# A transformer layer kernel on one core: P times V moved into the PSUM ring of the scores, conditioning moved two groups ahead, a third v buffer

## The edit

- `pv`'s results take banks of ring S in place of ring F (groups 0 to 2) and ring A (group 3). In ring S the items of a group g > 0 are now: four of scores, PV of tile 0, down products 0 of group g-1, PV of tile 1, down products 1.
- In PE's order (groups 1 and 2) chunks 0 and 1 of `pv` of tile 0 now stand behind `ffn_up` 0 and chunks 2 and 3 behind `ffn_up` 1; those of tile 1 stand around the second pair of `ffn_down`. In group 3 chunks 2 and 3 of tile 0 now stand ahead of the first pair of `ffn_down`, and chunks 2 and 3 of tile 1 behind the second pair.
- `v`'s evictions rotate through three buffers `vz` in place of two.
- `cond(g+1)`, which stood at the top of group g (g = 1, 2), is now `cond(g+2)` between the last `pv` and `wo_proj` of group g (g = 0, 1), and its evictions wait for `wo_proj`'s end.
- `y_out`, `o_out`, `k_blocks` and `o_lo` are put in a matching order on ScalarE and VectorE.
- GpSimd's clearing of `pbd[:, 1]` moves from ahead of the first gathers of the conditioning weights to behind them, and the clearing of `vz` covers three buffers.

```diff
--- before.py
+++ after.py
@@ -105,7 +105,7 @@
         kr = sb("kr", [P, KC, N])
         rot = sb("rot", [P, 2, N])
         kbd = sb("kbd", [P, GT, KC, BT, HG * T])
-        vz = sb("vz", [P, GT, NH // 2, 3 * HD])
+        vz = sb("vz", [P, 3, NH // 2, 3 * HD])
         pr = sb("pr", [P, 5, NH // 2, T])
 
         pbd = sb("pbd", [P, 2, NH // 2, BT, T])
@@ -192,11 +192,17 @@
         def A(g, k):
             return "A", 8 * g + k
 
+        def S_at(g):
+            return 8 * g - 2 if g else 0
+
         def S_scores(g, i):
-            return "S", 4 * g + 2 * max(0, g - 1) + i
+            return "S", S_at(g) + i
+
+        def PVi(g, t):
+            return "S", S_at(g) + 4 + (2 if g else 1) * t
 
         def S_down(g, h):
-            return "S", 4 * min(g + 2, G) + 2 * g + h
+            return "S", S_at(g + 1) + (5 + 2 * h if g + 1 < G else h)
 
         F_AT = {}
 
@@ -212,20 +218,18 @@
             f_fill((g, "LR"), (g, "LH"), (g, "W", 0), (g, "LT"), (g, "W", 1), (g, "GTR"))
             f_fill(*((g, "UP", r, j) for r in range(2) for j in range(4)))
 
-        f_fill((0, "PV", 0), (0, "PV", 1), (0, "WO", 0), (0, "WO", 1))
-        for _g in range(1, G - 1):
-            f_ffn(_g - 1)
-            f_fill((_g, "PV", 0), (_g, "PV", 1), (_g, "WO", 0), (_g, "WO", 1))
-        f_ffn(G - 2)
-        f_fill((G - 1, "WO", 0), (G - 1, "WO", 1))
+        for _g in range(G):
+            if _g:
+                f_ffn(_g - 1)
+            f_fill((_g, "WO", 0), (_g, "WO", 1))
         f_ffn(G - 1)
 
         def Fi(*name):
             return "F", F_AT[name]
 
-        def PVi(g, t):
-
-            return A(G, t) if g == G - 1 else Fi(g, "PV", t)
+        def vz_of(g, t):
+
+            return vz[:, (GT * g + t) % 3, :, :]
 
         def prep(name, k=0):
             return Fi(name, k)
@@ -388,7 +392,6 @@
         @block.gpsimd
         def _(pool):
             pool.memset(vz[:, :, :, :], 0.0).then_inc(vz_zero, 1)
-            pool.memset(pbd[:, 1, :, :, :], 0.0).then_inc(pbd_zero, 1)
 
             def cond_rows(t):
                 pool.indirect_dma_start(out=wg[:, t, :], out_offset=None,
@@ -467,6 +470,7 @@
             cond_rows(1)
             pool.wait_ge(d_ids, 16)
             cond_seqs()
+            pool.memset(pbd[:, 1, :, :, :], 0.0).then_inc(pbd_zero, 1)
             pool.wait_ge(d_permc, 16)
             pool.wait_ge(d_w["wk"], 16)
             perm_rows()
@@ -594,7 +598,7 @@
                 for e in range(2):
                     for j in range(4):
                         last = pe.matmul(bank(it)[32 * j:32 * j + 32, P * c:P * c + P],
-                                         vz[:, t, 4 * c + j, HD * e:HD * e + 2 * HD],
+                                         vz_of(g, t)[:, 4 * c + j, HD * e:HD * e + 2 * HD],
                                          pbd[:, c // 2, HC * (c % 2) + 2 * j + e, :, :],
                                          start=(e == 0), stop=(e == 1), skip_group_check=True)
                 last.then_inc(pv_done if c < KC - 1 else s_full(it), 1)
@@ -712,9 +716,6 @@
             for g in range(G):
                 more = g + 1 < G
                 if g:
-                    if more:
-                        cond(g + 1, 0)
-                        cond(g + 1, 1)
                     scores(g, 0)
                     lora_down(g - 1)
                     experts_base(g - 1, 0)
@@ -749,31 +750,40 @@
                 elif more:
                     qk(g + 1, "wk", K_, 0)
                     ffn_up(g - 1, 0)
+                    pv(g, 0, 0)
+                    pv(g, 0, 1)
                     qk(g + 1, "wk", K_, 1)
                     ffn_up(g - 1, 1)
+                    pv(g, 0, 2)
+                    pv(g, 0, 3)
+                    v(g + 1, 0)
                     ffn_down(g - 1, 0)
                     ffn_down(g - 1, 1)
-                    v(g + 1, 0)
-                    for c in range(KC):
-                        pv(g, 0, c)
+                    v(g + 1, 1)
+                    pv(g, 1, 0)
+                    pv(g, 1, 1)
                     ffn_down(g - 1, 2)
                     ffn_down(g - 1, 3)
-                    v(g + 1, 1)
-                    for c in range(KC):
-                        pv(g, 1, c)
+                    pv(g, 1, 2)
+                    pv(g, 1, 3)
                 else:
                     ffn_up(g - 1, 0)
                     pv(g, 0, 0)
                     pv(g, 0, 1)
                     ffn_up(g - 1, 1)
+                    pv(g, 0, 2)
+                    pv(g, 0, 3)
                     ffn_down(g - 1, 0)
                     ffn_down(g - 1, 1)
-                    pv(g, 0, 2)
-                    pv(g, 0, 3)
-                    for c in range(KC):
-                        pv(g, 1, c)
+                    pv(g, 1, 0)
+                    pv(g, 1, 1)
                     ffn_down(g - 1, 2)
                     ffn_down(g - 1, 3)
+                    pv(g, 1, 2)
+                    pv(g, 1, 3)
+                if g + 2 < G:
+                    cond(g + 2, 0)
+                    cond(g + 2, 1)
                 wo_proj(g, 0)
                 wo_proj(g, 1)
                 if g == 0:
@@ -833,10 +843,10 @@
                 it = A(g, V + t)
                 if g == 0 and t == 0:
                     sc.wait_ge(vz_zero, 1)
-                if g:
-                    wait_full(sc, PVi(g - 1, t))
+                if GT * g + t >= 3:
+                    wait_full(sc, PVi(*divmod(GT * g + t - 3, GT)))
                 wait_full(sc, it)
-                dst = vz[:, t, :, :].rearrange("p q (s f) -> p q s f", f=HD)[:, :, 0:3:2, :]
+                dst = vz_of(g, t).rearrange("p q (s f) -> p q s f", f=HD)[:, :, 0:3:2, :]
                 copy(dst, bank(it)[:, :].rearrange("p (q s f) -> p q s f", s=2, f=HD)).then_inc(s_free(it), 1)
 
             def exp(g, i):
@@ -935,10 +945,6 @@
             for g in range(G):
                 more = g + 1 < G
                 if g:
-                    if more:
-                        cond_hi(g + 1, 0)
-                        cond_hi(g + 1, 1)
-                if g:
                     exp(g, 0)
                     h_out(g - 1)
                     exp(g, 1)
@@ -956,25 +962,25 @@
                     gelu(g - 1, 0)
                     probs_block(g, 0, 1)
                     gelu(g - 1, 1)
+                probs_block(g, 1, 0)
+                if more:
+                    v_out(g + 1, 0)
+                o_out(g, 0)
+                if g:
                     y_out(g - 1, 0)
-                probs_block(g, 1, 0)
-                if more and g:
-                    o_out(g, 0)
-                    v_out(g + 1, 0)
-                    y_out(g - 1, 1)
-                elif more:
-                    v_out(g + 1, 0)
-                    o_out(g, 0)
-                else:
-                    o_out(g, 0)
                 probs_block(g, 1, 1)
                 if more:
                     v_out(g + 1, 1)
+                if g:
+                    y_out(g - 1, 1)
                 o_out(g, 1)
-                if not more:
-                    y_out(g - 1, 1)
                 x1_out(g, 0)
+                if g + 2 < G:
+                    wait_full(sc, Fi(g, "WO", 1))
+                    cond_hi(g + 2, 0)
                 x1_out(g, 1)
+                if g + 2 < G:
+                    cond_hi(g + 2, 1)
             h_out(G - 1)
             gate_exp(G - 1)
             gelu_table(G - 1)
@@ -1219,10 +1225,6 @@
             turn(0, 1)
             for g in range(G):
                 more = g + 1 < G
-                if g:
-                    if more:
-                        cond_lo(g + 1, 0)
-                        cond_lo(g + 1, 1)
                 if g:
                     max_shift(g, 0)
                     max_shift(g, 1)
@@ -1273,14 +1275,21 @@
                         rope(g + 1, 2)
                     if more:
                         rope(g + 1, 3)
-                        for t in range(GT):
-                            k_blocks(g + 1, t, 0)
-                            k_blocks(g + 1, t, 2)
+                        k_blocks(g + 1, 0, 0)
+                        k_blocks(g + 1, 0, 2)
                     o_lo(g, 0)
+                    if more:
+                        k_blocks(g + 1, 1, 0)
+                        k_blocks(g + 1, 1, 2)
                     o_lo(g, 1)
-                for i in range(2):
-                    add_x(g, i)
-                    x1_lo(g, i)
+                add_x(g, 0)
+                x1_lo(g, 0)
+                add_x(g, 1)
+                if g + 2 < G:
+                    cond_lo(g + 2, 0)
+                x1_lo(g, 1)
+                if g + 2 < G:
+                    cond_lo(g + 2, 1)
             logits_out(G - 1)
             gates_top(G - 1)
             gates_out(G - 1)
```

## The computation

```python
# cond: each sequence's tokens are mixed by a 32x32 matrix that its id picks
xc   = einsum('bct,bcd->bdt', x, weights[subjects])
# attention, 32 heads of 16, causal, rotary embedding on q and k
q, k, v = proj(xc, wq), proj(xc, wk), proj(xc, wv)
attn = softmax(mask(rope(q) @ rope(k).T / sqrt(16)))
x    = x + (attn @ v) @ wo.T
# base projection + top-2 gated LoRA experts, then a blockwise FFN on permuted channels
h    = x @ W.T + 2.0 * sum_e gate_e * ((x @ A_e.T) @ B_e.T)     # gates: top 2 of x @ Wr.T + bias
t    = gelu(h[:, perm] per block @ up) @ down
x    = x + t[:, unperm]
```

## Where the time went without the edit

| | |
|---|---|
| median of 3 runs | 252.77 us (252.18 to 253.22) |
| the profiled execution's own time | 251.96 us |
| its span | 250.2 us |
| PE busy | 205.5 us, 82% |
| VectorE (DVE) busy | 147.8 us, 59% |
| ScalarE (ACT) busy | 119.0 us, 48% |
| GpSimd (POOL) busy | 120.0 us, 48% |
| mean granted TensorE clock | 0.952 of full speed |
| PE's share of the chain that ended last | 60% |

### Profiler output for the unedited kernel

How to read it: one execution, slowest core, us unless ns; L and a number is a source line. 1 busy time by engine, 2 the same in 40 slices (tenths; PEclk the granted TensorE clock), 3 DMA queues, 4 the chain that set the end, 5 groups by cost and what they waited for, 6 DMA issues and landing times.

```text
span 250.2 us, 5702 instructions
## 1 busy us (share of the span) xinstructions
PE 205.5 (82%) x2404; PEld 176.3 (70%) x2404; DVE 147.8 (59%) x309; ACT 119.0 (48%) x199; POOL 120.0 (48%) x94
## 2 busy tenths in 40 slices
PE   0579997999699999995999999949994828987910
PEld 0579956997598999674988997739883615976500
DVE  3547999968757979681377794832688402235000
ACT  3271537744232238793161379651515995133720
POOL 8258959788700059698200396983003322500054
PEclk9999999999999999998899999998998895999995
DMA  7799823000013000003341000024200003320024
GB/s 235 213 358 344 282 64 107 3 0 3 1 48 125 0 3 3 3 3 42 42 128 45 3 0 0 3 27 59 88 3 0 1 0 45 45 84 0 3 25 59
DMA packets 11273, 15.60 MB, mean 62 GB/s; under 512 B 2320, under 2 KB 7088, under 8 KB 11248
## 3 DMA queue, kind: packets, MB, share of 16 engines
q1 hardware_dynamic: 8224, 11.65, 14.0%
q0 software_dynamic: 2736, 3.57, 9.3%
q10 hardware_dynamic: 288, 0.01, 0.1%
HBM read 10.91 MB, written 4.33 MB: 61 GB/s over the span
## 4 chain that ended last, share of the span: by engine, by line
PE 60%; DVE 14%; ACT 12%; issue 7%; POOL 2%; DMA 2%; POOLq 1%; ACTq 0%; DVEq 0%
PE ps_F L504 8%; PE ps_A L504 8%; PE ps_F L506 7%; PE ps_F L505 7%; PE ps_A L506 7%; PE ps_A L505 7%; ACT pbd L802 7%; PE ps_F L596 3%; PE ps_F L676 3%; PE ps_A L531 3%; PE ps_S L578 2%; ACT act L884 2%; POOL out L453 2%; ACT xc L802 2%; DVE xc L1005 2%
## 5 line engine op out<-in xcount | busy, mean ns | idle before, releaser
L461 POOL TENSOR_TENSOR pr<-pr,small 128x512 f32<-128x512 f32 x16 | 16.5, 1046 | 66.3 <-DVE small L1090 66.3
L802 ACT ACTIVATE pbd<-pr 32x512 f32<-32x512 f32 x64 | 40.2, 628 | 9.8 <-DVE pr L1096 5.0
L453 POOL DMA_INDIRECT out<-y,row_at x16 | 25.1, 1571 | 39.8 <-ACT y L802 36.1
L504 PE MATMUL ps_F<-xc,woT 128*128 128x256 f32 x64 | 19.7, 307 | 6.1 <-DVE xc L1005 6.1
L433 POOL TENSOR_TENSOR kbd<-kr,cst 128x512 f32<-128x512 f32 x16 | 20.7, 1318 | 2.7 <-PE ps_F L513 2.6
L418 POOL TENSOR_TENSOR rot<-rot,cst 128x512 f32<-128x512 f32 x14 | 18.1, 1292 | 7.7 <-DVE rot L1046 7.7
L1068 DVE TENSOR_TENSOR kbd<-kr,cst 128x512 f32<-128x512 f32 x16 | 19.9, 1280 | 2.4 <-POOL kr L422 2.4
L504 PE MATMUL ps_A<-xc,wqT 128*128 128x256 f32 x64 | 18.9, 296 | 2.7 <-DVE xc L1005 2.7
L505 PE MATMUL ps_F<-xc,woT 128*128 128x256 f32 x64 | 19.2, 300 | 0.0
L506 PE MATMUL ps_F<-xc,woT 128*128 128x256 f32 x64 | 19.1, 299 | 0.0
L802 ACT ACTIVATE x<-xt 128x512 fp32r<-128x512 f32 x8 | 5.0, 631 | 28.9 <-DVE xt L1108 28.9
(11 more groups left out here) (149 smaller groups left out, 606.0 us busy)
## 6 DMA issues: line engine op xcount, KB each, us to landing
xs<-in_x SPq DMA_DIRECT2D x4, 512.0 KB, 6.4
xt<-in_xT SPq DMA_DIRECT2D x4, 512.0 KB, 3.5
out<-xt SPq DMA_DIRECT2D x4, 512.0 KB, 3.7
pbd<-in_L_attn_wq SPq DMA_DIRECT2D x2, 512.0 KB, 4.7
act<-in_L_attn_wk SPq DMA_DIRECT2D x1, 1024.0 KB, 5.5
act<-in_L_attn_wv SPq DMA_DIRECT2D x1, 1024.0 KB, 8.2
act<-in_L_attn_wo SPq DMA_DIRECT2D x1, 1024.0 KB, 8.2
x<-in_L_cond_A SPq DMA_DIRECT2D x1, 256.0 KB, 9.8
```

The lines of the kernel that those rows point to most:

```text
L453: pool.indirect_dma_start(out=out, out_offset=bass.IndirectOffsetOnAxis(ap=row_at[:, g, c:c + 1], axis=0), in_=y[:, c, :], in_offset=None, ...
L461: pool.tensor_tensor(pr[:, i, :, :], pr[:, i, :, :], mx[:, i, :].unsqueeze(2).to_broadcast([P, NH // 2, T]), ALU.mult).then_inc(normed, 1)
L504: pe.matmul(dst, hi_l, hi_r, start=start, stop=False, skip_group_check=skip)
L802: return sc.activation(dst, src, ACT.Copy)
```

## Timing with the edit

Run time went down by 3.3%.

The changed kernel takes 244.78 us (median of 4 runs, 243.91 to 250.32) against 252.83 us (252.18 to 253.22): a ratio of 0.967 with a 95% interval of 0.963 to 0.971. Measured again later beside other kernels it took 248.69 us (246.29 to 250.33) against 252.75 us, ratio 0.981 (0.974 to 0.988). The ratios leave out executions more than 1.5% above the fastest of their kernel, such as the one of 250.32 us; the second profile of the changed kernel is of such a one, and so are those with the conditioning put back, with the clearing put back and with two v buffers (249.56 to 251.83 us).

The account below looks back on a forecast made before the run. Behind the first two groups PE was taken to set the time in the middle. Terms -3.6 - 2.0 - 2.4 + 1.0 + 0.3 = -6.7 from 252.8 gave 246.1 us; predicted 246.2, range 243.5 to 249.5.

Parts of the forecast that it names:

- The forecast term of 3.6 us: Groups 0 and 1: conditioning moved into PE's 2.02 us wait ahead of the output projection costs nothing, -1.8 us each, -3.6.
- PV ahead of its old place: Groups 1 and 2: the 1.16 us wait for probabilities goes, -1.1 each; other work moves in front, about -2.0 in both.
- The strongest way to the other side: PV of tile 1 waits in the shared ring for VectorE, +6.0 over three groups; with low clock and start collision 255.4 us.
- The clock term: Output projections of groups 1 and 2 return to full clock with at most one gap left, -1.7 each; counted -2.4 of 3.4.
- The start: Clearing moved behind the gathers at the kernel's start: index operation freed, conditioning blocks perhaps held, net +0.3 us.
- the two prices that the forecast netted: At the start: about -0.5 us from freeing VectorE's index operation, against up to +1.2 if the clearing holds the conditioning blocks.
- The loss forecast in group 3: Group 3: PV tiles share one bank, tile 1 waits for tile 0's split, last PV stands behind down products, +1.0 us.

## Review

### Why the time fell, and where the prediction was right and wrong

The prediction was 246.2 us with a range of 243.5 to 249.5, faster with a chance of 0.90. The first measurement gave 244.78 us against 252.83, a later one of the same kernel 248.69 against 252.75; both lie in the range and both are faster.

Below, the stage of a group is the stretch of PE's timeline from the start of its scores to that of the next group's (for group 0 from its first PV): 25.67, 51.63 and 49.53 us in groups 0, 1 and 2 before; 23.60, 46.38 and 49.10 in one profile of the changed kernel, 23.81, 47.68 and 48.96 in another. The second is called the usual one, because two more kernels that share its group 1 took 47.67 and 47.68 there.

**The main cause is the conditioning in PE's wait ahead of the output projection.** Before, PE waited 2.02 us for the last PV to be split and then ran 1.8 us of conditioning behind the projection. Moved into the wait, it costs nothing. With this half alone in the kernel before the time was 247.73 us against 252.36 (ratio 0.980, 0.971 to 0.989), and with everything but this half it was 250.56 (ratio 0.987, 0.976 to 0.998), a time that also holds what the moved clearing costs at the start. In the traces the stage of group 0 shrank by 2.0 us with it and that of group 1 by 3.3, of which about 1.6 are this and 1.7 the clock. The forecast term of 3.6 us for the two groups was right: 2.0 + 1.6.

**PV ahead of its old place was expected to give 2.0 us in groups 1 and 2 and gave about 1.3 there.** The 1.16 us wait for the last block of probabilities is gone, as forecast. What the forecast left at nothing is that the wait ahead of the projection grows: from 2.02 to 2.48 us in group 2 (2.60 and 2.45 in groups 1 and 2 with the conditioning put back). In those profiles the split starts about 1.0 us after the end of PE's last PV record, before it started 0.56 us after. With the conditioning put back the stages of groups 0, 1 and 2 were 0.4, 2.4 and 0.65 us shorter than before; in group 1, 1.7 of the 2.4 is the clock, so without it this half is worth some 1.7 us over the three groups. How it divides between the order of PV, the ring and the orders of the evictions was not tested. The forecast named no use for the third v buffer; it has one. With two, the eviction of v waits for the last PV and stands ahead of the split, the wait of group 2 grows from 2.46 to 3.36 us, and the stages of groups 1 and 2 are 0.9 and 1.0 us longer in the profiles (the times, 247.12 to 251.84 us against 246.29 to 250.33, overlap).

The strongest way to the other side that the prediction named, PV of tile 1 held up in the shared ring until VectorE has split tile 0, came in group 3 alone. In groups 0 to 2 no profile has a wait ahead of PV of tile 1; in group 1 of the first, VectorE ends that split at 108.80 us and PV starts at 109.34.

**The clock term was right for one group and wrong for the other.** The forecast took full clock in the output projection with at most one wait left in front of it, and counted 2.4 of 3.4 us. Group 1 went from 7.43 us at 0.77 to 5.60 at 1.00. Group 2 stayed, 7.37 us at 0.78 before and 7.26 at 0.76 after, behind a lone wait of 2.48 us. That this wait is the reason was shown by filling it with eight products that nothing reads: the projection took 5.74 us at 1.00 and the stage shrank by 1.4 to 1.55 us. That is one profile; in five with the early PV and the wait left as it was the projection took 7.11 to 7.26 us. Counting waits was the wrong measure. In one and the same execution a lone wait of 2.60 us kept the full clock in group 1 and a lone wait of 2.45 lowered it in group 2. What decides between the two is open. The 1.7 us also belongs to neither half: either alone brought it back in group 1, each in one profile, so the two halves' gains there, 3.3 and 2.4, add up to 1.7 more than the 4.0 us that the whole gives in the usual profile (51.63 to 47.68). The Trainium skill ("TensorE: Matmul & The Clock Gate", "What's actually happening") says that the throttled level is the default and that activity releases it. The filled wait agrees: 7.26 us against 5.74 for the same products.

**The start was mis-sized: forecast +0.3 us, measured +1.1 or more.** The clearing that moved behind the gathers freed the index operation (0.74 to 0.23 us), but the gathers it releases, issued 0.4 us earlier, landed no earlier (blocks at 8.43 us against 8.21), and the blocks took 1.64 us in place of 0.74 beside the clearing. PE's first product moved from 9.10 to 10.22 us (10.31 to 10.62 in four more profiles with the clearing there, whose blocks took 1.87 to 2.23 us). With the clearing back in front the blocks took 0.74 us and PE began at 9.53. So of the two prices that the forecast netted, the gain of 0.5 us on the index operation brought PE nothing, and the loss was real. The Trainium skill ("SBUF — State Buffer", "SBUF: two separate sides") describes one port pair of GpSimd and VectorE that is "an **exclusive lock**, not a bandwidth split", which the instruction that starts first holds to its end, on VectorE's side for operations in a two-port mode. Both places of the clearing agree with a lock, as VectorE's operation ends when the clearing does or shortly after (3.89 us behind 3.86 before, 10.07 behind 9.80 now); in which mode VectorE ran no row shows.

**The loss forecast in group 3 (+1.0 us) hangs on the clock.** PV of tile 1 did wait for VectorE's split of tile 0 as forecast (4.06 us, where it had waited 4.16 for the probabilities), and it started 13.70 us behind the first up products in place of 13.08. But from those up products to the output projection it was 19.67 us, against 19.65 before and 19.70 in the kernel before with the conditioning alone moved. Over all six profiles with the new order it was 19.49, 19.56 and 19.67 us where the last two chunks of PV ran at full clock (1.04 or 1.05 us), 20.07 where they took 1.36, and 21.21 and 21.22 where they took 1.91 and 1.94. Both of these last are of executions near 250 us (249.56 and 250.33). So by itself the new order cost nothing here; why the clock is lower there in some executions is open.

The sum by stages, up to the start of group 3's scores: in the usual profile +1.42 at the start, -1.86, -3.95 and -0.57 in groups 0 to 2, together -4.96 us; in the first profile +1.04 - 2.07 - 5.25 - 0.43 = -6.71. The forecast up to there was -3.6 - 2.0 - 2.4 + 0.3 = -7.7. It was too large by the clock of group 2, by the wait that grew behind the early PV and by the start. That the whole span of the first profile still fell by 6.9 us, against 6.7 forecast, is luck in part: the 1.0 us of group 3 did not come, and group 1 was another 1.3 us shorter than usual. How the two medians of one kernel come to differ by 3.9 us is shown for the profiles alone: 3.45 of 5.2 us arise behind the start of group 3's scores, where the clock changes its level at other places in each execution, and 1.3 in group 1. Why they do is open.

### What to carry to other kernels

When an in-order engine waits for another's short chain (here 2 us of split ahead of a projection), look for work that needs nothing of that chain and stands right behind; moved into the wait it is free, if its own buffers (bank, inputs, and the tile that its result overwrites) are free by then. Price a gap twice, by its length and by the clock of what follows, and expect two edits that each remove part of a gap to share the clock's gain rather than add it. Moving a clearing away from one short VectorE operation on the critical chain helps only if it lands on none: look at what VectorE does there in the new place.

### What was not expected of the hardware

- Filling PE's wait with useless products shortened the kernel's stage: 7.26 us to 5.74 us for the same output projection, granted clock 0.76 to 1.00.
- The same idle length does not decide the level: lone waits of 2.60 us and, in group 0 before, of 2.02 us kept 1.00; those of 2.43, 2.45, 2.46 and 2.48 us led to 0.76 to 0.78.
- A GpSimd clearing of 1.8 us lengthened four small VectorE operations from 0.74 to 1.64 us, and to 1.87 to 2.23 us in four more profiles.
- At the start PE's products took 0.41 us each and then 0.28, from a moment that differs between executions, while the granted clock is given as 1.00 for both.
- ScalarE started 1.2 to 2.2 us after the start of the same two chunks of PV, without any difference in PE's records (1.18 in one profile, 2.18 in another).
